# Reordering the ends of a fused Mamba-2 mixer and LoRA expert gate kernel

## The edit

- The prologue loads x tiles 0 to 3 ahead of the weight `wdt`, and the split of `wdt` moves behind the scaling on ScalarE and GpSimd. The fourth base tile is issued ahead of the transposes `hT`, and each `ffn` product waits only for its own half of `hwT`.
- In every group the first gate of the last pair moves from GpSimd to VectorE, and the low part of the sixth weight tile of `ow` from VectorE to GpSimd.
- Behind the last group both last sums of squares stand ahead of all `rest` calls; `norm` follows three of them where it followed five.
- The last output tile is made, scaled, added and stored in two halves of 256 columns, the halves in banks 0 and 1.

```diff
                  + [("proj", 0, 0), ("proj", 1, 1), ("proj", 2, 4), ("proj", 3, 5)]
-                 + [("base", m, FF_BANKS[m]) for m in range(3)]
+                 + [("base", m, FF_BANKS[m]) for m in range(4)]
                  + [("hT", f, f) for f in range(2)]
-                 + [("base", 3, FF_BANKS[3])]
                  + [("T", 0, 4), ("T", 1, 5)]
...
         def _(sp):
-            sp.dma_start(xin[:, 0, :], d["x"][0]).then_inc(s_x[0], 16)
-            sp.dma_start(wdt[:, :], d["wdt"]).then_inc(s_wd, 16)
-            for m in range(1, NC):
+            for m in range(NC):
                 sp.dma_start(xin[:, m, :], d["x"][m]).then_inc(s_x[m], 16)
+                if m == 3:
+                    sp.dma_start(wdt[:, :], d["wdt"]).then_inc(s_wd, 16)
             sp.dma_start(hpar[:, :], d["hpar"]).then_inc(s_par, 16)
...
                 pool.memset(iot[:, e:e + 1], float(e)).then_inc(s_const, 1)
-            pool.wait_ge(s_hi, 1)
-            pool.tensor_tensor(wdtl[:, :], wdt[:, :], wdth[:, :], ALU.subtract).then_inc(s_lo, 1)
             for b, hb in enumerate(LN_PARTS):
...
                     pool.tensor_tensor(shift[:, hb], shift[:, hb], rstd[:, hb], ALU.mult).then_inc(s_rstd, 1)
+            pool.wait_ge(s_hi, 1)
+            pool.tensor_tensor(wdtl[:, :], wdt[:, :], wdth[:, :], ALU.subtract).then_inc(s_lo, 1)
             pool.wait_ge(s_hi, 2)
...
             def ffn_(m):
+                pe.wait_ge(s_hw, 1 + m // CH)
                 if m == 0:
-                    pe.wait_ge(s_hw, 2)
                     pe.wait_ge(s_bt, 32)
...
-            hi(0, wdth, wdt, s_wd)
             def scaled(m):
...
                     scaled(m + 1)
+                if m == 3:
+                    hi(0, wdth, wdt, s_wd)
                 made(act, "x", m)
...
         OW_OWN = 4
-        OW_POOL = 5
+        OW_POOL = 6
         oacc = sb("oacc", [P, NC, HID])
...
         g_hi, g_lo = sem("g_hi", NC + 1), sem("g_lo", NC + 1)
-        front_hi, front_lo = sem("front_hi"), sem("front_lo")
+        front_hi, front_lo, half_made = sem("front_hi"), sem("front_lo"), sem("half_made")
         out_made, out_added = sem("out_made", NC), sem("out_added", NC)
...
             sp.dma_start(x_end, d["x"].rearrange("m p f -> p m f")).then_inc(fin_in[0], 16)
-            for m in range(NC):
+            for m in range(NC - 1):
                 sp.wait_ge(fin_add[0], m + 1)
                 sp.dma_start(d["out"][m], th[:, sl(m % 2)]).then_inc(fin_st[m % 2][0], 16)
-            for i in range(2):
-                sp.wait_ge(fin_st[i][0], 16 * NC // 2)
+            for f in range(2):
+                cols = slice(f * HID // 2, (f + 1) * HID // 2)
+                sp.wait_ge(fin_add[0], NC + f)
+                sp.dma_start(d["out"][NC - 1][:, cols], th[:, HALF + cols.start:HALF + cols.stop])\
+                    .then_inc(fin_st[1][0], 16)
+            sp.wait_ge(fin_st[0][0], 16 * NC // 2)
+            sp.wait_ge(fin_st[1][0], 16 * NC // 2 + 16)
...
                 if not first:
+                    need(pool, ow_lo_dve, g, NP - OW_POOL, 1)
                     add_sq(g, NP - 1, 0, 1)
...
                     if p + 1 == NP:
-                        gate(g, p, 0)
-                        need(pool, ow_lo_dve, g, NP - OW_POOL)
+                        low_out(g, OW_OWN + 1)
                     if p:
...
+            need(pool, ow_lo_dve, G, NP - OW_POOL, 1)
             add_sq(G, NP - 1, 0, 1)
+            add_sq(G, NP - 1, 1, 1)
             pool.wait_ge(fin_in[0], 32)
-            for m in range(2):
-                rest(m)
-            add_sq(G, NP - 1, 1, 1)
-            for m in range(2, 5):
+            for m in range(3):
                 rest(m)
             norm(G, 1)
-            for m in range(5, NC):
+            for m in range(3, NC):
                 rest(m)
...
                 return mm
...
+            def output_halves(g, m):
...
+                need(pe, g_lo, g, m + 2)
+                need(pe, out_added, g, 2)
+                for f in range(2):
+                    cols = slice(f * HID // 2, (f + 1) * HID // 2)
+                    for p in range(NP):
+                        for i, (gt, wt) in enumerate(split_terms(g_high(m)[:, p * P:(p + 1) * P], g_low(p, m),
+                                                                 ow_high(p), ow_low(p))):
+                            mm = pe.matmul(bank(f)[:, cols], gt, wt[:, cols], start=p == 0 and i == 0,
+                                           stop=p == NP - 1 and i == 2)
+                    did(mm, out_made if f else half_made)
...
             inter(G, NP - 1, 1, 1)
-            for m in range(1, NC):
+            for m in range(1, NC - 1):
                 output(G, m, 1, True)
...
                     variance(G, 1)
+            output_halves(G - 1, NC - 1)
...
-            def gate_last(g, back):
-
-                need(dve, y_done, g, 2 * NP, back)
-                need(dve, z_done, g, 2 * NP, back)
-                did(dve.tensor_tensor(gT[:, NP - 1, sl(1)], y[:, 1, :], zb[:, (NP - 1) % 2, sl(1)], ALU.mult), gated)
+            def gate_last(g, h, back=0):
...
+                need(dve, y_done, g, 2 * NP - 1 + h, back)
+                need(dve, z_done, g, 2 * NP - 1 + h, back)
+                need(dve, gated, g, 2 * NP - 2 + h, back)
+                did(dve.tensor_tensor(gT[:, NP - 1, sl(h)], y[:, h, :], zb[:, (NP - 1) % 2, sl(h)], ALU.mult), gated)
...
                 low_first(g, slice(FRONT if last else 0, NP - 1), 1)
-                if last:
-                    low_out(g, OW_POOL)
                 combine(g, NP - 1, 0)
-                for p in range(OW_POOL + last, NP - 1):
+                gate_last(g, 0)
+                for p in range(OW_POOL, NP - 1):
                     low_out(g, p)
...
             combine(G, NP - 1, 1, 1)
-            gate_last(G, 1)
+            gate_last(G, 1, 1)
             low_g(G, 3, 1, FRONT)
...
             dve.wait_ge(fin_in[0], 32)
-            for m in range(NC):
+            for m in range(NC - 1):
                 need(dve, out_made, G, m + 1, 1)
...
                 dve.tensor_tensor(th[:, sl(m % 2)], acc[:, sl(m % 2)], oacc[:, m, :], ALU.add).then_inc(fin_add[0], 1)
+            m = NC - 1
+            dve.wait_ge(fin_rest[0], 2 * NC)
+            dve.wait_ge(fin_st[1][0], 16 * (m // 2))
+            for f in range(2):
+                cols = slice(f * HID // 2, (f + 1) * HID // 2)
+                part = slice(HALF + cols.start, HALF + cols.stop)
+                if f:
+                    need(dve, out_made, G, NC, 1)
+                else:
+                    dve.wait_ge(half_made[0], 1)
+                dve.wait_ge(fin_add[0], m - 1)
+                did(dve.scalar_tensor_tensor(acc[:, part], bank(f)[:, cols], rs[:, m:m + 1],
+                                             g2_end[:, m, cols], ALU.mult, ALU.mult), out_added)
+                need(dve, out_added, G - 1, m + 1 + f)
+                dve.tensor_tensor(th[:, part], acc[:, part], oacc[:, m, cols], ALU.add).then_inc(fin_add[0], 1)
```

More of the change, by code:

```diff
@@ L1446, in group @@
                     combine(g, NP - 1, 1, 1)
-                    gate_last(g, 1)
+                    gate_last(g, 1, 1)
                     low_g(g, 3, 1)
```

## The program it belongs to

```
xn = layernorm(x)                                  # x: 1024 tokens x 512
proj = xn @ in_proj_w.T                            # 8192 gate, 8192 + 2*8*128 conv, 128 dt
xBC = silu(causal_conv4(proj_xBC) + conv_b)        # hs, B, C
y = ssd(hs, -exp(A_log), B, C, D, softplus(dt))    # chunked state scan, 128 heads, 8 groups
g = y * silu(gate)
g = g * rsqrt(mean(g*g over each group's 1024) + eps) * norm_w
s = g @ out_w.T                                    # back to 512
f = silu(xn @ W_base.T + b + top2-of-8 LoRA experts(xn))
out = x + s * f
```

## Baseline

| what | value |
|---|---|
| median of 3 runs (lowest to highest) | 1653.59 us (1652.83 to 1654.24) |
| time of the profiled execution; its span | 1654.57 us; 1652.9 us |
| TensorE matmul busy | 1632.0 us, 99% |
| VectorE busy | 1357.7 us, 82% |
| ScalarE busy | 1176.1 us, 71% |
| GpSimd busy | 1004.3 us, 61% |
| granted TensorE clock, mean | 0.999 of full speed |

### Its profile

One profiled execution on the slowest core, in us unless ns is written; L12 is line 12 of the kernel. 1 busy time (PEld: TensorE's weight loads), 2 busy tenths in 40 slices (PEclk: granted clock), 3 DMA queues, 4 the chain that ended last, 5 costly groups with the idle time before them and its releaser, 6 DMA issues.

```text
span 1652.9 us, 28825 instructions
## 1 busy us (share of the span) xinstructions
PE 1632.0 (99%) x9912; PEld 1368.3 (83%) x9912; DVE 1357.7 (82%) x2231; ACT 1176.1 (71%) x2464; POOL 1004.3 (61%) x745
## 2 busy tenths in 40 slices
PE   7999999999999999999999999999999999999997
PEld 6788888888888888888888888888888888888886
DVE  7779984899849998499876998589984999849996
ACT  5379963799638994499836897379963899549981
POOL 3058861588516884188823787158861688417887
PEclk9999999999999999999999999999999999999999
DMA  3252321222122221223113222132212222122231
GB/s 128 81 199 81 101 66 50 92 96 91 52 83 90 84 84 40 102 90 97 53 39 122 90 92 70 38 110 96 91 52 79 91 86 84 39 102 78 95 136 52
DMA packets 78401, 140.58 MB, mean 85 GB/s; under 512 B 18096, under 2 KB 20144, under 8 KB 77104
## 3 DMA queue, kind: packets, MB, share of 16 engines
q1 hardware_dynamic: 78256, 138.73, 25.4%
HBM read 132.41 MB, written 6.30 MB: 84 GB/s over the span
## 4 chain that ended last, share of the span: by engine, by line
PE 72%; DVE 7%; ACT 6%; issue 5%; POOL 4%; DMA 0%; ACTq 0%; DVEq 0%; POOLq 0%
PE ps L913 38%; PE ps L942 14%; PE ps L1024 6%; PE ps L1035 5%; PE ps L1013 5%; PE ps L999 3%; ACT lm L1137 2%; DVE acc L1317 2%; POOL sqa L805 1%; ACT lm L1145 1%; DVE gT_r L1421 1%; DVE lm L1384 1%; PE ps L981 1%; POOL gT L796 1%; POOL lm L789 1%
## 5 line engine op out<-in xcount | busy, mean ns | idle before, releaser
L913 PE MATMUL ps<-xnT_hi_r,wh 128*128 128x512 f32 x1128 | 464.1, 411 | 0.3 <-PEq L48 0.3
L913 PE MATMUL ps<-xnT_hi_r,wl 128*128 128x512 f32 x1128 | 441.8, 392 | 0.0
L913 PE MATMUL ps<-xnT_lo_r,wh 128*128 128x512 f32 x1128 | 440.2, 390 | 0.0
L1137 ACT ACTIVATE lm<-cb,sTg 128x128 f32<-128x128 f32 x1024 | 325.7, 392 | 115.4 <-PE ps L942 115.0
L781 POOL TENSOR_TENSOR xdl<-xdt,sTg 128x512 f32<-128x512 f32 x128 | 161.2, 1260 | 279.9 <-issue 210.0
L1317 DVE SCALAR_TENSOR_TENSOR acc<-ps,cpar,acc 128x1023 f32<-128x1023 f32 (+2 forms) x213 | 272.7, 1280 | 26.0 <-ACT acc L1117 21.0
L913 PEld LDWEIGHTS ps<-xnT_hi_r,wl 128*128 128x128 f32 x1128 | 211.7, 188 | 48.1
L775 POOL TENSOR_TENSOR wl<-wraw,wh 128x512 fp32r<-128x512 f32 x140 | 181.4, 1296 | 107.0 <-ACT wh L1110 107.0
L913 PEld LDWEIGHTS ps<-xnT_hi_r,wh 128*128 128x128 f32 x1128 | 212.5, 188 | 38.0 <-issue 1.9
L913 PEld LDWEIGHTS ps<-xnT_lo_r,wh 128*128 128x128 f32 x1128 | 212.9, 189 | 37.2
L805 POOL TENSOR_TENSOR sqa<-sqa,sqb 128x512 f32<-128x512 f32 x112 | 189.3, 1693 | 81.0 <-ACT sqb L1150 65.3
(11 more groups left out here) (215 smaller groups left out, 3061.3 us busy)
## 6 DMA issues: line engine op xcount, KB each, us to landing
cb<-cum_rows SPq DMA_DIRECT2D x128, 512.0 KB, 3.8
wraw<-wt_in SPq DMA_DIRECT2D x144, 256.0 KB, 3.3
ow<-owt_in SPq DMA_DIRECT2D x8, 2048.0 KB, 7.7
xin<-x_in SPq DMA_DIRECT2D x8, 256.0 KB, 4.9
ffn_factor<-ff SPq DMA_DIRECT2D x8, 256.0 KB, 2.0
xnT_lo<-ffn_factor SPq DMA_DIRECT2D x1, 2048.0 KB, 8.8
xnT_hi<-x_in SPq DMA_DIRECT2D x1, 2048.0 KB, 15.3
out<-th SPq DMA_DIRECT2D x8, 256.0 KB, 2.0
```

The lines of the kernel that those rows point to most:

```text
L913: mm = pe.matmul(bank(proj_bank(n, h)), wt[:, n % 3, k * P:(k + 1) * P], xt[:, k, sl(h)], start=i == 0, stop=i == 3 * KT - 1)
L1137: i = act.activation(lm[:, 2 * h + a, chunk(c)], cb[:, a, chunk(cc)], ACT.Relu, bias=sT[:, 0, cc, 2 * p + a:2 * p + a + 1], scale=-1.0)
```

## Expected

TensorE was taken to bound the kernel, busy 1632.0 of 1652.9 us. The terms -2.3, -0.3, -1.2, -0.7 and -0.4 summed to -4.9, taken as -4.4 for likely losses: 1649.2 us, range 1647.5 to 1651.0.

## Timing with the edit

New time over old: 1.0017, so close to no change.

| | before | after |
|---|---|---|
| median | 1654.01 us (20 runs, 1652.83 to 1656.00) | 1656.82 us (20 runs, 1655.25 to 1660.68) |
| ratio to before | | 1.0017, 95% interval 1.0011 to 1.0023 |
| profiled execution; its span | 1654.57 us; 1652.9 us | 1660.68 us; 1658.9 us |
| TensorE matmul busy | 1632.0 us | 1634.0 us |
| VectorE busy | 1357.7 us | 1368.2 us |

The kernel became 0.17% slower, about 2.8 us, where 4.4 us faster was forecast. The forecast range (1647.5 to 1651.0 us) does not hold the measured time.

The account below looks back on a forecast made before the run.

Parts of the forecast that it names:

- the work of both engines is about equal: 0: At the seven inner group boundaries: the exchanged gate and split leave VectorE and GpSimd about equal work, with over 1 us slack: 0.
- The wait for GpSimd's last sum of squares, put ahead of the output work, -2.3: At the end: the sum comes right behind the square, so TensorE's longest wait inside the run, 2.3 us, goes: -2.3.
- The low weight parts, of which the last were to come earlier behind the last group, -0.3: At the end: TensorE's 0.6 us wait for the last low weight parts goes, but 0.3 is returned: -0.3.
- The tail, the last tile made in two halves, -1.2: Behind the last matmul: about 0.9 us of VectorE work instead of 2.5 us to the end; net -1.2 behind earlier matmuls.
- the 0.5 to 1 us set against them: In the tail: 48 matmuls of 256 columns were to cost 0.5 to 1 us more than 24 of 512.
- -0.7 for the x tiles loaded first: At the start: the second x tile, loaded first, starts the scaling some 0.8 us sooner; counted as -0.7.
- -0.4 for the wait ahead of the transposes of `hT`: In the prologue: base tile 3 ahead of the transposes covers TensorE's 0.4 us wait for hs: -0.4.
- The way to end slower: At all eight boundaries: GpSimd's sixth split, contending with VectorE, comes 1 us late: +8, 1657 us; slower had chance 0.03.

## Afterwards

### Why the prediction was wrong

**The main cause.** The kernel became 2.8 us slower because the change moved a wait and so took out a pause: 1.94 us in which GpSimd, at each of the seven inner group boundaries, held still until VectorE had made its low weight parts. Without it GpSimd's additions run while VectorE works on the same stretch, and an instruction of VectorE that meets one of GpSimd takes 1.0 to 1.1 us more (the gate, the product `gT`, 1.67 us beside 0.69 us; the split, a subtraction that makes a low part of `ow`, 1.78 us beside 0.68 us). Three instructions of the stretch between VectorE's first y and its second combine of the last pair met GpSimd, where two did before (1.79 and 2.31 us). The stretch took 6.97 us before (821.10 to 828.07 us) and 7.49 us after; it grew by 0.5 us only, as before VectorE had stood idle in it for 0.42 us, waiting for ScalarE's square. So VectorE reaches the second gate 0.5 us later. The square, the last sum and TensorE's variance matmuls follow, and TensorE, which has no slack there, waits 0.6 us at six boundaries and 0.2 us at one, 3.7 us in all. With the pause alone put back and all else of the change kept, only one wait of 0.2 us was left and the kernel took 1652.22 us, 4.6 us less than the changed kernel. About 3.5 us for the boundaries, 1.8 us gained behind the last projection and some 0.7 us that the new prologue may cost leave 2.4 of the 2.8 us.

**The step that failed: "the work of both engines is about equal: 0" at the seven inner boundaries.** The prediction took the work of the exchange as equal (on VectorE a gate of 0.7 us comes and a split of 0.7 us goes), and said that GpSimd's split of the sixth weight tile would come in time; it did. It did not weigh when they run. It has no term for the moved wait, as if that were only idle time of an engine with slack, though the timeline before showed both the pause and, next to it, VectorE's split at 0.68 us where its neighbour beside GpSimd took 1.79 us. The stretch on VectorE that ends in the last sum had a slack of nearly nothing: before, TensorE already waited 0.2 us for that sum at one boundary. That step was taken as 0 and measured +3.5 us: the stage between the first and the last projection took 1501.2 us before and 1504.7 us with the exchange and the moved wait alone, and 1501.1 us in the changed kernel with the pause put back.

**The first explanation after the result was only half right.** That the gate collides with GpSimd's split is true, but freeing the gate of it (GpSimd held until the gate was done) gave 1657.85 us: the gate fell to 0.69 us, and the collision moved to the next instructions, 0.94 and 1.79 us.

**The wait for GpSimd's last sum of squares, put ahead of the output work, -2.3: right.** It was 2.3 us at the end before, and no trace with the sums ahead of the output work has a wait for them at the end. (The exchange alone had shrunk it to 0.2 us as well, so the two changes did not each have 2.3 us to win.)

**The low weight parts, of which the last were to come earlier behind the last group, -0.3: not seen.** TensorE's wait for them was 0.6 us before and 0.7 us after: without the pause, additions stood against VectorE's splits at the end too. With the pause back and the rest of the change kept there is no such wait in the list, and the stage behind the last projection fell from 64.1 to 63.0 us.

**The tail, the last tile made in two halves, -1.2: wrong in two sizes.** The 48 matmuls of 256 columns start 0.117 us apart, so 48 take 5.6 us, as the 24 of 512 columns (0.232 us apart) do; the 0.5 to 1 us set against them did not arise. But GpSimd's last `rest` ends 2.7 us later than before when only the end is changed (1646.5 against 1643.8 us), not 1 us. VectorE waits for it with its first half, for 1.15 us in the changed kernel. From the start of the last tile's scaling to the end of the span it took 4.0 us in one piece before and 4.0 us in two halves after, so the halves gained nothing at their place. From the last projection to the end of the span the changes were worth 1.8 us (65.9 to 64.1 us), where -2.3, -0.3 and -1.2 had been added to -3.8.

**The start, -0.7 for the x tiles loaded first and -0.4 for the wait ahead of the transposes of `hT`: not there.** The second x tile's statistics did start 0.9 us earlier, but ScalarE's table load of 1.28 us came to stand behind the first shift, and the first scaling was 0.35 us later than before. The Trainium skill, "ScalarE: Activation LUTs", section "What ACT_TABLE_LOAD costs", measures about 1283 ns for the load alone; the trace agrees with 1.28 us. With the load brought to the start of ScalarE's queue by a copy that nothing reads, TensorE started at 7.70 us, not 8.86 us, and nothing was left of it at the fifth tile, where VectorE's scaling took 1.48 us instead of 0.55 us beside the moved split of `wdt` on GpSimd; the kernel took 1657.03 us. At the transposes of `hT` the wait of 0.4 us for `hs` went, and one of 0.8 us for VectorE's `acc` came at the next transposes. Whether the changed prologue costs something in the end stays open: beside a ratio of 0.9990 with the changes of the end alone stands one of 0.9994 with the prologue as well, about 0.7 us, and the intervals overlap.

**The way to end slower** was named as GpSimd's split of the sixth weight tile coming 1 us too late for TensorE at eight boundaries, which gave 1657 us. The split was in time; the contention that it spoke of was real, but it acted on VectorE's side, through the pause, and cost 0.5 us at seven boundaries. That 1657 us lies beside the measured 1656.82 us is luck: 3.5 us stand where +8 was counted, and most of the gains that it was added to did not come.

### What to carry to other kernels

A wait that lets an engine stand idle can be a guard: before taking it out, look which instructions of another engine run in the idle time, and compare their durations there with the same instructions beside a busy neighbour. Where VectorE and GpSimd both work on SBUF, weigh an exchange by how many of their instructions will overlap in the stretch that TensorE waits for, not by their sum. After reordering a prologue, look where the table load of ScalarE has gone, and what the moved instructions now run beside.

### What was not expected of the hardware

- Shielding one VectorE instruction from GpSimd moved the collision to the next ones: the gate fell from 1.67 to 0.69 us, a split of 128 columns rose from 0.28 to 0.94 us, and VectorE's stretch from its first y to its second combine took 7.62 us where it had taken 7.49 us.
- Matmuls of 256 columns, each with its own weight load of 128x128, start 0.117 us apart, half of the 0.232 us of 512 columns: cutting the tile in two cost TensorE nothing that the trace shows.
- A scaling on VectorE with one tensor from SBUF and a column of factors took longer beside a GpSimd subtraction too: 1.48 us and 1.33 us where 0.55 us is usual, and both ended 0.28 to 0.29 us behind the subtraction.
- One execution had a single gap of 2.2 us on TensorE, behind a VectorE multiplication that lasted through three instructions of GpSimd in a row (3.51 us; the longest in the seven other traces took 1.78 us). A lower granted clock followed (0.93 over those 25 us), and the execution was 3.9 us over the median.
